# Expert pieces dealt over the slots of a scan by another table

### What is the reference?

```python
def step(h, inp):                     # over 1024 positions, for each state n
    dtt, ut, bt, ct = inp
    dA = jnp.exp(dtt[..., None] * A)
    h = h * dA + (dtt * ut)[..., None] * bt[:, :, None, :]
    y = jnp.einsum('bkdn,bkn->bkd', h, ct)
    return (h, y)
...
h = jax.nn.gelu(jnp.einsum('bsd,edh->ebsh', x, w1) + b1[:, None, None, :], approximate=False)
y = jnp.einsum('ebsh,ehd->ebsd', h, w2) + b2[:, None, None, :]
out = jnp.einsum('bse,ebsd->bsd', masked, y)
```

### What does the change do?

Only the table changes: how many pieces have been issued by the end of each part. Each row of it holds six slots (18 values).

```diff
-        PACE = (0, 0, 5, 5, 10, 10, 12, 14, 15, 18, 19, 21, 22, 23, 25, 26, 27, 30,
-                31, 33, 35, 36, 38, 40, 41, 43, 45, 48, 49, 51, 53, 54, 56, 58, 60, 62,
-                64, 65, 68, 70, 72, 75, 78, 79, 81, 83, 84, 86, 88, 90, 92, 94, 95, 99,
-                101, 102, 104, 106, 107, 109, 109, 111, 113, 114, 115, 115, 116, 118, 120, 121, 123, 125,
-                126, 128, 130, 132, 134, 135, 138, 139, 141, 143, 144, 146, 148, 150, 152, 154, 156, 160,
-                162, 164, 165, 168, 169, 171, 173, 174, 176, 178, 180, 182, 184, 185, 188, 190, 191, 196,
-                197, 198, 200, 201, 202, 205, 206, 208, 210, 211, 213, 215, 216, 218, 220, 222, 224, 225,
-                228, 229, 231, 233, 234, 236, 238, 240, 242, 247, 250, 250)
+        PACE = (3, 3, 8, 8, 11, 12, 14, 16, 18, 19, 21, 24, 25, 27, 28, 30, 30, 30,
+                31, 33, 35, 36, 38, 40, 41, 43, 45, 47, 49, 51, 53, 55, 57, 59, 61, 63,
+                64, 66, 69, 70, 73, 75, 77, 79, 80, 83, 84, 86, 88, 90, 92, 94, 96, 98,
+                99, 101, 102, 104, 105, 107, 109, 110, 112, 113, 115, 115, 116, 118, 120, 121, 123, 125,
+                126, 128, 130, 132, 134, 135, 138, 139, 141, 143, 145, 147, 149, 151, 153, 155, 158, 160,
+                161, 163, 165, 167, 169, 171, 173, 175, 177, 179, 180, 183, 184, 186, 188, 190, 192, 194,
+                195, 197, 199, 200, 202, 205, 206, 208, 210, 211, 213, 215, 216, 218, 220, 222, 224, 225,
+                228, 229, 231, 233, 235, 237, 239, 241, 245, 248, 250, 250)
```

### What does the profiler show before the change?

How to read it: one execution, slowest core, us unless ns; L and a number is a source line. 1 busy time by engine, 2 the same in 40 slices (tenths; PEclk the granted TensorE clock), 3 DMA queues, 4 the chain that set the end, 5 groups by cost and what they waited for, 6 DMA issues and landing times.

```text
span 4346.2 us, 26831 instructions
## 1 busy us (share of the span) xinstructions
PE 3468.4 (80%) x9129; PEld 1627.1 (37%) x9240; DVE 3280.1 (75%) x2096; ACT 1996.3 (46%) x2060; POOL 3063.7 (70%) x1422
## 2 busy tenths in 40 slices
PE   5655656467898999477898998586999986989999
PEld 2222222135433333155343343254343332744443
DVE  5999899889888988889888889898888885100000
ACT  2434334344565656454665555444656554211111
POOL 3888787789898979798889888798989884000000
PEclk8777777678899999688999999787999998989999
DMA  2111111111232323111232232111232231012222
GB/s 83 50 48 44 44 48 59 45 35 56 80 103 91 105 95 107 59 35 56 97 99 95 99 112 87 50 41 72 97 104 97 93 104 55 23 44 80 73 73 73
DMA packets 79409, 316.23 MB, mean 73 GB/s; under 512 B 9244, under 2 KB 16284, under 8 KB 79272
## 3 DMA queue, kind: packets, MB, share of 16 engines
q1 hardware_dynamic: 79272, 314.51, 21.7%
HBM read 306.55 MB, written 7.93 MB: 72 GB/s over the span
## 4 chain that ended last, share of the span: by engine, by line
PE 31%; DVE 28%; ACT 16%; POOL 14%; issue 10%; DMA 0%; another core or an unknown queue 0%; SPq 0%; POOLq 0%; DVEq 0%; ACTq 0%
DVE h L974 16%; PE ps L1478 11%; PE ps L1496 9%; POOL h L498 7%; POOL acc L514 7%; ACT ps L629 5%; DVE dbu L959 5%; ACT L629 3%; PE ps L1210 3%; PE ps L1341 2%; ACT hid L758 2%; ACT L758 2%; DVE dtu L950 1%; DVE ps L1116 1%; PE ps L1373 1%
## 5 line engine op out<-in xcount | busy, mean ns | idle before, releaser
L498 POOL TENSOR_TENSOR h<-h,cbc 128x1024 f32<-128x1024 f32 (+1 forms) x768 | 1559.5, 2035 | 491.9 <-DVE h L974 489.9
L974 DVE TENSOR_TENSOR_SCAN h<-ps,dbu 128x1024 f32<-128x1024 f32 x768 | 1756.2, 2287 | 190.3 <-ACT ps L629 153.0
L514 POOL TENSOR_TENSOR acc<-acc,h 128x1024 f32<-128x1024 f32 x620 | 1471.6, 2387 | 80.7 <-ACT acc L560 28.0
L629 ACT ACTIVATE ps<-dt,ch 128x1024 f32<-128x1024 f32 x768 | 858.7, 1118 | 1453.5 <-DVE h L974 1451.0
L1496 PE MATMUL ps<-hid,ring 128*128 128x512 f32 x2304 | 1074.8, 608 | 13.8 <-ACT gvar L578 4.9
L1478 PE MATMUL ps<-xln,ring 128*128 128x512 f32 x2304 | 1045.8, 599 | 22.5 <-ACT dt L619 17.8
L959 DVE TENSOR_TENSOR dbu<-dtu,ps 128x1536 f32<-128x1536 f32 (+2 forms) x576 | 897.8, 1559 | 122.9 <-PE ps L1306 103.9
L1496 PEld LDWEIGHTS ps<-hid,ring 128*128 128x128 f32 x2304 | 446.4, 195 | 537.6 <-issue 510.3
L1478 PEld LDWEIGHTS ps<-xln,ring 128*128 128x128 f32 x2304 | 440.9, 192 | 550.1 <-issue 517.6
L758 ACT ACTIVATE hid<-ps,b_sb 128x512 f32<-128x512 f32 x384 | 256.4, 686 | 453.8 <-PE ps L1478 452.0
L1341 PE MATMUL ps<-h,ident 128*128 128x512 f32 x512 | 352.2, 828 | 102.5 <-POOL h L498 102.5
(11 more groups left out here) (130 smaller groups left out, 2165.1 us busy)
## 6 DMA issues: line engine op xcount, KB each, us to landing
ring<-in_wpk SPq DMA_DIRECT2D x192, 768.0 KB, 4.3
cbc<-c_rows SPq DMA_DIRECT2D x256, 512.0 KB, 3.7
spare<-in_x SPq DMA_DIRECT2D x7, 1536.0 KB, 8.2
out<-x SPq DMA_DIRECT2D x4, 1536.0 KB, 6.2
ring<-qk_rows SPq DMA_DIRECT2D x4, 576.0 KB, 5.9
ring<-in_wqkv SPq DMA_DIRECT2D x4, 576.0 KB, 6.9
tmp<-in_gmat SPq DMA_DIRECT2D x4, 448.0 KB, 3.6
u<-in_x SPq DMA_DIRECT2D x1, 1536.0 KB, 8.7
```

The source lines that it names most:

```text
L498: pool.tensor_tensor(h[:, j, first:], h[:, j, first:], cbc[:, n % 2, first:], ALU.mult).then_inc(hc_done, 1)
L514: pool.tensor_tensor(acc[:, j, :], so_far[:, j, :], h[:, j, :], ALU.add).then_inc(acc_done, count)
L629: act.activation(banks(DA, 2), dt[:, k % 2, j, :], ACT.Exp, scale=nega[:, j, n + k * N:n + k * N + 1]).then_inc(da_done, 1)
L974: dve.tensor_tensor_scan(rev(h[:, j, :], k), rev(banks(DA, 2), k), rev(dbu[:, n % 2, j, :], k), 0.0, ALU.mult, ALU.add).then_inc(scan_done, 1)
```

### How fast was the old version?

| | before |
|---|---|
| time, median of 3 | 4347.21 us |
| profiled execution: its own time | 4348.01 us |
| profiled execution: span | 4346.2 us |
| TensorE matmuls busy | 3468.4 us, 80% |
| VectorE busy | 3280.1 us, 75% |
| GpSimd busy | 3063.7 us, 70% |
| ScalarE busy | 1996.3 us, 46% |
| the chain that ended last | PE 31%, DVE 28%, ACT 16%, POOL 14%, issue 10% |

### What happened to the run time?

New time over old: 1.0078, so slower.

The kernel after takes 4381.97 us, the median of 4 runs (4380.28 to 4382.96), against 4347.37 us for the kernel before in the same rounds (4346.05 to 4350.06). The ratio is 1.0078, with a 95% interval of 1.0061 to 1.0096: 34.6 us, or 0.8%, slower.

A forecast was written before the change was run, and what follows sets the result against it. Changed slots were taken as bound by two engines, TensorE full in quiet slots with GpSimd close behind. Net 3.5 + 3 - 2 - 0.5 = 4 us an image, 12 us over three, gave 4335 us, range 4312 to 4359.

The forecast's parts named there:

- TensorE is full in quiet slots, and no work is removed, so only idle time can be won: Slots 28 to 30: 17 pieces keep TensorE busy 36.43 of 36.54 us; it idles at direction ends and group sums.
- Slot 36 gains 3.5 us an image, since piece 101 leaves the place ahead of the half row of B: Slot 36: piece 101, 3.62 us directly before B's second half row, goes behind it; gain about 3.5 us.
- Slot 48 gains 3 us an image: Slot 48: one piece before C's half row and the expert's output one part earlier start the product about 3 us sooner.
- One piece more in slots 28 to 30 costs up to 2.1 us, and nothing at 44 to 46, where slot 47 gives it back: Slots 28 to 30 and 44 to 46: one more piece on full TensorE exposes up to 2.1 us; slot 47 repays 44 to 46.
- the sum: Net gain per image: 3.5 + 3 - 2 - 0.5 = 4 us, 12 us over three images.
- The slots that make rows cost 1 us together: Slots 22, 38, 54 and 55 get a piece more, about 1 us together.
- The strongest way to the other side: pieces moved into slots 18 and 19 stop the scan by 4 us: Slots 18, 19: pieces ahead of half rows cost some 4 us; full stretches 2 more each; 4358 us; slower over 0.2%: 0.22.

The follow-up runs named there:

- the blocks: Kernel before with the new table only in slots 45 to 48, 28 to 31, 35 to 39, or everywhere else: -5.9, +10.2, +18.0 and +27.3 us.

### Why was the prediction wrong?

The time was predicted at 4335 us, 0.3% faster, in a range of 4312 to 4359; it is 4382 us, 0.8% slower. (A slot is one state of the scan, 64 an image; the pieces are the experts' matmuls beside it, and between the three parts of a slot TensorE makes the half rows of B and C that VectorE needs, in the seventh and eighth slot of a direction the next direction's rows in place of that of C, and in slots 36 and 37 the group sums for the next image's normalisation.) The main cause of the measured outcome: the new table evens out how many pieces a slot has, but the scan does not wait for a slot's pieces; it waits for the half rows, and in many places more TensorE work now stands directly ahead of a half row, while waits that a piece had filled are left empty or nearly so. With a single first-layer piece of slot 39 moved from ahead of the making of rows to behind it, and every slot's count kept, the kernel took 4364.92 us against 4346.67, 18.2 us more: 10.2 us over three images in that slot and the two behind it, 2.3 us an image by the order and 1.7 more in the two where TensorE's clock fell, and most of the rest in later, untouched slots. With only slots 28 to 31 changed it took 10.2 us more; with slots 35 to 39 alone 18.0 us more. The one gain, at the end of the third direction, gave 5.9 us when only slots 45 to 48 were changed.

Point by point:

- *TensorE is full in quiet slots, and no work is removed, so only idle time can be won.* This held. TensorE's idle time did not fall but rose by 18.3 us, and the same matmuls took 16.6 us longer at a lower clock.
- *Slot 36 gains 3.5 us an image, since piece 101 leaves the place ahead of the half row of B.* This is the step that failed most. It looked at what leaves and not at what takes its place: pieces 99 and 100 and the gate row (which opens the next expert) went behind the group sums, which wait for a bank that VectorE frees late. In the middle image TensorE's longest wait there grew from 2.79 to 7.25 us, and VectorE's for the half row from 3.75 to 5.98. Instead of winning 3.5 us slot 36 lost 0.4, 0.4 and 2.3 us, and slots 36 to 38 together 1.2, 2.7 and 0.2. With pieces 99 to 101 moved behind the group sums and the half row in slot 36, and nothing else changed, the kernel took 5.0 us more.
- *Slot 48 gains 3 us an image.* The mechanism was right and the size too small: slots 47 and 48 won 5.9 to 7.6 us an image, since VectorE's wait of 3.61 us for the half row of C went and TensorE's for the expert's output fell from 5.69 to 3.38 (middle image), and slot 49 took back 1.5 to 2.5.
- *One piece more in slots 28 to 30 costs up to 2.1 us, and nothing at 44 to 46, where slot 47 gives it back.* The first was the right kind of cost but too small: 1.5 us in the slots and 1.6 more in slot 31, where the clock was 0.86 in all three images instead of 0.93; with the same pieces in slot 31 and the clock at 1.00 it took 1.7 us less than before. The second held: slots 45 and 46 lose about 1.1 us, and by the last product with B in slot 47 the scan is 1.4 to 1.7 us ahead of the old one, counted from slot 45. Slots 50 and 61 also got a piece more, which the sum left out: 4.4 us over the images in slots 50 to 52, 3.9 in 61 and 62.
- *The slots that make rows cost 1 us together.* Wrong in place and size, and the sum took 0.5 us where the text had 1. Slot 22, which it named, keeps its four pieces; slot 39, which it left out, went from two to three, with two first-layer pieces instead of one ahead of its second half row of B. Slot 39 alone cost 2.3 us in each image.
- *The strongest way to the other side: pieces moved into slots 18 and 19 stop the scan by 4 us.* Slot 19 took 1.6 to 1.8 us more in each image, and slot 20 another 0.3 in the middle one; in the others slot 20 gave 1.4 back. The time was not lost there but in many small places.
- *What no step had:* the clock. In the middle image slot 23, whose last two parts were emptied, left TensorE idle for 4.60 us, and slot 24 then ran at 0.61 of the clock: 15.85 us against 12.58 with the same work in image 3, where 0.81 was granted (14.24 before, at 1.00). Nor did a step have the last slot of the last image: an expert's output now comes ahead of its last scan, which starts 11.00 us into the slot instead of 7.01, and no work follows beside which that could be hidden.

What stays open: how much of the 34.6 us is the order of the pieces and how much the clock that fell behind it; the two can be told apart only in the few slots where the same pieces ran at both clocks (24, 31 and 39). And in slot 37 of the middle image the scan waits 4.22 us for ScalarE, whose gelu now comes between the group's statistics and the next decay, and in the first two images that slot loses 2.9 and 2.8 us. That this is the reason is read from the trace alone.

### What carries over to other kernels?

When filler work is dealt out beside a chain, count what stands between two deliveries that the chain waits for, not what a stage holds in all, and ask of each piece which wait it fills where it stands: a piece ahead of an instruction that must wait anyway can be free, and the same piece behind it costs nearly its full time (2.3 of 2.65 us in slot 39 at the full clock). Read this for every part that a change touches, also where the total stays as it is. And price an idle time that you open on TensorE at the slow matmuls that may follow it, not at its own length (1.7 us more in the same slot, where the clock fell).

### What did the runs show of the hardware?

Whether TensorE's clock falls after a short idle time is not settled by that idle time alone. Windows of slots 23 and 24 of the kernel after, in images 2 and 3, the same instructions in both:

```profile
2132.59:2145.31 12.72, 8.12 (x19) 3.56 (x20) 10.07 (x6) 7.81 (x8) 12.64 (x7) 0.95 0.29 103
2145.31:2161.16 15.85, 15.83 (x24) 6.12 (x25) 12.72 (x8) 8.01 (x7) 15.77 (x8) 0.61 0.18 50
```

```profile
3095.83:3108.55 12.72, 8.12 (x19) 3.56 (x20) 10.07 (x5) 7.81 (x8) 12.64 (x7) 0.92 0.29 103
3108.55:3121.13 12.58, 12.55 (x25) 5.16 (x26) 12.54 (x8) 8.01 (x7) 12.50 (x7) 0.81 0.23 76
```

After 4.60 us idle in both, the granted clock of slot 24 is 0.61 in one and 0.81 in the other, a mix of the two levels of 1.2 and 2.4 GHz, and the slot differs by 3.3 us. It reaches places that were not touched. With one first-layer piece alone moved by one part in slot 39, slots 53 and 54 of the last image, 14 slots later, read as follows; below it the kernel before:

```profile
3500.27:3515.89 15.62, 13.85 (x25) 5.37 (x25) 15.05 (x10) 7.81 (x8) 11.32 (x6) 0.78 0.27 84
3515.89:3534.66 18.77, 16.99 (x41) 7.35 (x41) 11.31 (x7) 7.80 (x8) 11.31 (x7) 1.00 0.31 113
```

```profile
3486.80:3501.92 15.12, 13.17 (x31) 5.33 (x31) 14.95 (x11) 7.81 (x8) 10.80 (x6) 1.00 0.23 87
3501.92:3518.20 16.28, 14.50 (x35) 6.24 (x36) 11.31 (x7) 7.81 (x8) 11.81 (x7) 1.00 0.38 130
```

Slots 51 and 52 ahead of them have the same lengths and the same work in both kernels at a clock of 1.00, and TensorE's longest wait in slot 53 is 1.72 us in both. Behind it the four second-layer records that open the expert took 1.98 us before and 3.78 with the change: the clock fell to 0.78 in slot 53, pieces slid into slot 54, and the two slots took 3.0 us longer. So a kernel's time moves by several us in places that a change does not touch. That would explain why the blocks' times do not add up, and why ten runs with slots 28 to 31 changed lie between 4349.3 and 4360.7 us; one trace of each kernel does not show it.

The Trainium skill, page "TensorE: Matmul & The Clock Gate", section "What's actually happening", says that the clock follows how busy the engine was in a window that is free-running and not tied to the kernel, so that the point of change depends on where in it the work falls. The two readings of slot 24 agree with that.

The Trainium skill, page "PSUM — Partial Sum Buffer", section "Engine vs sequencer instructions", says that matmuls start and complete in program order. The trace of slot 36 agrees: piece 99, which had come ahead of the group sums before, started only when they had been done, while TensorE stood idle for 7.25 us.
